# Five pieces of the first chunk's neighbour sums as split products, and norms two pairs a step

**Profiler page.** One profiled execution on the slowest core, in us unless ns is written; L12 is line 12 of the kernel. 1 busy time (PEld: TensorE's weight loads), 2 busy tenths in 40 slices (PEclk: granted clock), 3 DMA queues, 4 the chain that ended last, 5 costly groups with the idle time before them and its releaser, 6 DMA issues.

```text
span 1019.8 us, 14924 instructions
## 1 busy us (share of the span) xinstructions
PE 996.1 (98%) x5666; PEld 876.4 (86%) x5666; DVE 528.6 (52%) x1020; ACT 366.5 (36%) x610; POOL 386.5 (38%) x414
## 2 busy tenths in 40 slices
PE   6999999999999999999999999999999999999997
PEld 2478888889897888998989899998989898888897
DVE  5465666656646464434444444444444455555554
ACT  5434334343344343333333333333333333333332
POOL 0122343443452027725170715345170728433330
PEclk9999999999999999999999999999999999999999
DMA  8568868787743024431322435251322311212210
GB/s 302 158 182 244 253 207 261 235 239 236 229 144 109 1 75 147 141 98 46 106 80 86 131 113 187 61 197 51 116 78 73 110 37 48 88 58 68 62 59 31
DMA packets 56105, 131.25 MB, mean 129 GB/s; under 512 B 6016, under 2 KB 30848, under 8 KB 56032
## 3 DMA queue, kind: packets, MB, share of 16 engines
q1 hardware_dynamic: 45616, 99.46, 32.2%
q0 software_dynamic: 10416, 30.81, 8.5%
HBM read 91.98 MB, written 38.27 MB: 128 GB/s over the span
## 4 chain that ended last, share of the span: by engine, by line
PE 92%; DVE 4%; DMA 2%; ACT 1%; issue 1%; SPq 0%; DVEq 0%
PE bank L1317 44%; PE bank L1333 23%; PE bank L1237 16%; PE bank L1230 5%; PE bank L1256 2%; PE bank L1348 1%; DMA adj_raw<-adj_in 1%; DVE adj_l L860 1%; DVE zx_l L869 1%; DVE gT_l L1172 1%; PE bank L1288 1%; PE bank L1287 1%; PE bank L1272 0%; DMA x_all<-x_in 0%; ACT zx_h L700 0%
## 5 line engine op out<-in xcount | busy, mean ns | idle before, releaser
L1317 PE MATMUL bank<-xTc_h,W 128*128 128x512 f32 (+2 forms) x1488 | 457.4, 369 | 0.0
L1317 PEld LDWEIGHTS bank<-xTc_h,W 128*128 128x128 f32 x1488 | 276.7, 189 | 33.9
L1317 PE MATMUL bank<-xTc_l,W 128*128 128x512 f32 (+2 forms) x744 | 274.4, 369 | 0.0
L1134 DVE TENSOR_TENSOR g<-bank,sil 128x512 f32<-128x512 f32 (+2 forms) x186 | 116.6, 627 | 296.9 <-ACT sil L780 296.7
L1333 PE MATMUL bank<-W,gT_h 128*128 128x256 f32 x1308 | 246.4, 286 | 6.9 <-DVE gT_l L1172 6.5
L1333 PEld LDWEIGHTS bank<-W,gT_h 128*128 128x128 f32 x1308 | 210.4, 190 | 21.0 <-DVE gT_l L1172 13.0
L780 ACT ACTIVATE sil<-bank 128x512 f32<-128x512 f32 (+2 forms) x186 | 101.6, 546 | 346.7 <-PE bank L1317 346.6
L1237 PE MATMUL bank<-adj_h,xn_hl 128*128 128x512 f32 (+1 forms) x624 | 188.9, 376 | 4.4 <-DVE adj_l L860 4.4
L1333 PE MATMUL bank<-W,gT_l 128*128 128x256 f32 x654 | 185.0, 283 | 0.0
L1172 DVE TENSOR_TENSOR gT_l<-g,gT_h 128x512 fp32r<-128x512 f32 (+2 forms) x186 | 141.8, 762 | 60.9 <-ACT gT_h L784 60.2
L784 ACT ACTIVATE gT_h<-g 128x512 fp32r<-128x512 f32 (+2 forms) x186 | 108.0, 581 | 131.7 <-DVE g L1134 131.7
(11 more groups left out here) (111 smaller groups left out, 627.6 us busy)
## 6 DMA issues: line engine op xcount, KB each, us to landing
adj_raw<-adj_in SPq DMA_DIRECT2D x65, 512.0 KB, 4.1
raw_w<-experts_in SPq DMA_DIRECT2D x30, 768.0 KB, 4.4
adj_raw<-adj_in SPq DMA_DIRECT2D x26, 384.0 KB, 4.3
sorted_dram<-zrow POOLq DMA_DIRECT2D x54, 128.0 KB, 4.1
sorted_dram<-zrow POOLq DMA_DIRECT2D x20, 256.0 KB, 4.7
xt<-sorted_dram SPq DMA_DIRECT2D x8, 512.0 KB, 3.8
y_dram<-y_ring SPq DMA_DIRECT2D x8, 512.0 KB, 2.9
xt<-sorted_dram SPq DMA_DIRECT2D x8, 384.0 KB, 5.1
```

What stands on the lines that cost most here:

```text
L1134: dve.tensor_tensor(g[b][:, 0:n * P], bank[2 * b + 1][:, 0:n * P], sil[b][:, 0:n * P], ALU.mult).then_inc(s_chunk_product, 1)
L1317: mm = pe.matmul(dst[:, 0:n * P], w, moving, start=(k == 0), stop=(k == 3 * DC - 1))
```

**Old kernel.**

| what | value |
|---|---|
| median of three runs | 1021.63 us |
| the profiled execution's own time | 1021.61 us |
| its span in the trace | 1019.8 us |
| granted TensorE clock over the span | 1.00 |
| TensorE matmul (PE) busy | 996.1 us, 98% |
| VectorE (DVE) busy | 528.6 us, 52% |
| ScalarE (ACT) busy | 366.5 us, 36% |
| GpSimd (POOL) busy | 386.5 us, 38% |
| share of the chain of waits that ended last on PE | 92% |

**Task.**

```python
x = x + _L0_gnn_ref(_layernorm(x, axis=-1), adj, L0_gnn_weight, L0_gnn_bias)
x = x + _L0_ffn_ref(_layernorm(x, axis=-1)[None], gate_w, w1, w3, w2, sw1, sw3, sw2)[0]

def _layernorm(x, axis=-1, eps=1e-05):
    m = jnp.mean(x, axis=axis, keepdims=True)
    v = jnp.var(x, axis=axis, keepdims=True)
    return (x - m) / jnp.sqrt(v + eps)

def _L0_gnn_ref(inp, adj, weight, bias):
    return jnp.matmul(adj, jnp.matmul(inp, weight)) + bias     # computed here as (adj @ inp) @ weight
```

**Change tried.** The last five pieces (8 to 12) of the first chunk are no longer in `WHOLE`: for them the rows and the adjacency block are split, and each product is three matmuls. `NORMED[u]` says how many pairs are normed by the end of step u: one a step up to the third, then two a step, so that all 13 are normed by the end of step 7. Pairs 8 to 12 are split in their own step; pairs 0 and 1 are split in steps 11 and 12, and pairs 2 to 7 in the first six steps of the second chunk. Within a step the higher pair is split first.

```diff
-WHOLE = tuple(range(PIECES))
-SPLIT_STEP = {u: u + 3 for u in WHOLE}
+WHOLE = tuple(range(8))
+SPLIT_STEP = {u: PIECES - 2 + u if u < 2 else PIECES - 1 + u - 1 for u in WHOLE}
+
+NORMED = [1, 2, 3, 5, 7, 9, 11] + [PIECES] * (PIECES - 7)
...
 def rows_split_at(step):
-    return [u for u in range(PIECES) if SPLIT_STEP.get(u, u) == step]
+    return [u for u in reversed(range(PIECES)) if SPLIT_STEP.get(u, u) == step]
...
             for u in range(PIECES):
-                norm(u)
-                if u + 2 < PIECES:
-                    deviation(u + 2)
+                for v in range(NORMED[u - 1] if u else 0, NORMED[u]):
+                    norm(v)
+                    if v + 2 < PIECES:
+                        deviation(v + 2)
                 for v in rows_split_at(u):
                     high_xn(v)
                 if u not in WHOLE:
...
             for u in range(PIECES):
-                if u + 1 < PIECES:
-                    inverse(u + 1)
-                if u + 2 < PIECES:
-                    stats(u + 2)
-                    mean_var(u + 2)
+                for v in range(NORMED[u - 1] if u else 0, NORMED[u]):
+                    if v + 1 < PIECES:
+                        inverse(v + 1)
+                    if v + 2 < PIECES:
+                        stats(v + 2)
+                        mean_var(v + 2)
                 for v in rows_split_at(u):
                     low_xn(v)
                 if u not in WHOLE:
```

**Estimate beforehand.** The prediction took TensorE to bound the kernel in the first chunk and almost everywhere. It summed -4.5 us for five split pieces and +0.3 us at the chunk's end to -4.2 us: 1021.6 to 1017.4 us, range 1015.6 to 1021.0.

**Outcome.**

| | median us | lowest us | runs |
|---|---|---|---|
| before | 1022.99 | 1020.65 | 20 |
| after | 1019.67 | 1017.28 | 20 |

The account below looks back on a forecast made before the run.

Parts of the forecast that it names:

- 4.5 us for five pieces: First chunk on TensorE: five pieces go from plain, 3.62 us each, to split, 2.73 us each, saving 4.5 us.
- 0.3 us at the end of the chunk: End of first chunk on ScalarE: a rounding and a row split precede taking out the sums, adding 0.3 us.
- Feeding the split pieces: First chunk from the ninth piece: ScalarE, VectorE and loads keep up with 2.73 us a piece, so none waits.
- all norms done near 28 us: First chunk on ScalarE: at 1.61 us a step without splits, norms finish near 28 us, before the ninth piece at 37.3.
- The second chunk: Three more row splits lie in the second chunk on engines with idle time; all else moves forward.
- The strongest way to the other side: Split pieces: loads landing in 8 us instead of 4.1 make each wait about 2 us; kernel about 1027 us.

**Why the prediction of 1017.4 us, a gain of 4.2 us, was right in the outcome, and where a term was mis-sized.**

**The main cause.** The kernel became faster because TensorE, which had no wait in the first chunk, spends less time on the last five of its 13 pieces (a piece is a pair of tiles of normed rows and the adjacency block that belongs to it). In the steady state a piece in plain fp32 is eight instructions of 0.429 us, 3.43 us; the same piece with both factors split into a rounded part and a remainder, and three matmuls for each product, is twelve instructions of 0.228 us, 2.74 us. Five pieces: 5 x 0.69 = 3.45 us. The stage from the first matmul to the rounding of its sums became 3.35 us shorter (47.02 to 43.67 us), and the whole traced execution 3.1 us (1019.8 to 1016.7 us). The medians of 20 runs each differ by 3.3 us (1022.99 to 1019.67); the ratio, 0.9952 with an interval of 0.9938 to 0.9967, stands for 3.4 to 6.3 us, and at about the same clock (0.998 or more, 9 runs before and 12 after) the medians lie 3.9 us apart. The forecast was faster by 0.4%, within half a per cent at a chance of 0.72. It held, but only just: the ratio is 0.48%, and its interval reaches over the half per cent. How much of the total lies beyond the 3.35 us of the stage the runs do not resolve. That the forecast's 4.2 us lie inside the interval is in part luck, since two errors in its sum cancelled in part, as follows. The Trainium skill, in "FP8 and Floating Point Precision", section "TensorE Precision Notes", says that a true fp32 matmul takes four passes through the array. The trace agrees: a plain product takes 2 x 0.429 = 0.858 us against 0.228 for one split matmul, 3.8 times as much, and a split product needs three of those.

**The term that was too large: 4.5 us for five pieces.** The forecast divided the whole first chunk, 47.00 us, by its 104 instructions, and took the average of 0.452 us as the price of each. But the first five instructions stood 0.85 us apart and all from 12.67 us on 0.43: about 2.4 us belong to the start of TensorE and not to any piece, and no split of later pieces takes them away. Read from 16.96 us on, the weight loads of the same trace give 88 instructions in 37.77 us (to 54.73 us, where the next chunk's first weights are loaded), 0.429 each. The term should have been 3.45 us. That the slow start is TensorE's own was shown by a run with four useless matmuls ahead of the first piece: the real ones then ran at 0.43 us from the first on, and the stage was 41.56 us instead of 43.67, with the DMA engines, ScalarE and VectorE just as busy. That the missing 1.1 us were not lost to waits the trace of the kernel after shows, in which TensorE has no wait in the first chunk, and a run with three split pieces instead of five: they took 2.75 us each, the five 2.74.

**The term that did not come: 0.3 us at the end of the chunk.** The forecast had the rounding of the sums held up by a row split ahead of it on ScalarE. The order is as foreseen: the split ends at 51.78 us and the rounding starts at 51.79. But the last piece, at 38.07 + 5 x 2.737 = 51.75 us, ends almost with it, so the order costs about 0.03 us, and the gap to the next chunk's second piece was 3.05 us, against 3.11 before. The chain shows the path: a block's load is asked for when the third split piece ends, at 46.29 us, and from there come its landing, its rounding and the row split. By the forecast's sizes that is 4.1 + 1.06 + 0.62 = 5.78 us, against 5.47 us that the last two pieces take: the 0.3 us. Two sizes in it were too large: the block landed in 3.90 us, where the forecast took the median of the whole kernel (in this stretch, 34 to 52 us, the median was 3.6 us, before and after), and ScalarE began the row split 0.96 us after the block's rounding, not 1.06. Together the first term, 1.1 us too large as a gain, and this one, 0.3 us too large as a loss, made 4.2 us of the stage's 3.35.

**Feeding the split pieces.** The forecast said that ScalarE, VectorE and the loads keep up, with all norms done near 28 us. They were done at 31 us, so 3 us later than forecast but 7 us before the first split piece, and no split piece of the first chunk waited. Norming two pairs a step was not needed for that: with one pair a step the five split pieces took 13.75 us against 13.72, though ScalarE then rounded the last blocks back to back, and the last split piece had its operands only about 0.7 us before its start. Norming two pairs a step without the split products left the stage at 47.63 us, no shorter than before.

**The second chunk.** The forecast said that row splits moved there find idle time. They did: the second chunk's sums are rounded 3.66 us earlier than before, against 3.57 us for the first chunk's (55.36 to 51.79).

**The strongest way to the other side**, loads landing in 8 us, did not occur: they landed in 3.6 us in median from 34 to 52 us.

**What to carry to other kernels.**

Price an instruction from a stretch in its steady state, not by dividing a stage that holds the engine's start; here that average was 5% too high for the part, and 30% too high for the difference (4.5 us for 3.45), since a saving is the difference of two prices. Where a kernel computes in plain fp32 because its helpers are busy at the start, find the piece from which they are free and split from there. Here it cost TensorE no wait, even with one norm a step left among the splits, when ScalarE had about 3.0 us of work a step against 2.74 us of a piece. It rounded the first block to be split 6.8 us before TensorE came to it (33.94 against 40.70 us) and the fifth still 3.1 us before (48.60 against 51.65). Compare so small a gain stage by stage in the traces, as the total also carries changes of the clock and of the first load.

**What the runs showed of the hardware that was not expected.**

- TensorE starts slowly: the first instructions stood 0.85 us apart instead of 0.43, five or more of them, in every kernel traced, and the loss was 2.4 to 3.3 us from run to run. The granted clock of those windows still reads 1.00; the spacing shows it, and the weight loads, which took 0.34 us each instead of 0.19. In the run with extra matmuls all eight of those were slow, and after 0.9 us of idling the real ones were fast. The Trainium skill, in "TensorE: Matmul & The Clock Gate", section "What's actually happening", says that the idle array runs at 1.2 GHz until it has been kept busy, and then at 2.4 GHz. The factor of two in the spacing agrees.
- The clock can fall late in a kernel whose TensorE hardly waits. With the norms alone and with three split pieces the granted clock was 0.50 (1.2 of 2.4 GHz) from 840 to 850 us, in the first of them with a matmul wait of 1.0 us as the only one from 800 to 860 us, and the spans were 4 us longer than before's 1019.8. The traced executions before and after had 1.00 there. What TensorE did ahead of the fall does not tell them apart: with the norms alone it was busy for 35.00 us from 800 to 835 us and 4.02 of the next 5, with one wait of 0.98 us at 838.10; in the kernel before it was 35.00 and 3.96 us, with one wait of 0.97 us at 837.85, and the clock stayed. What decides it stays open.
- The first load of rows landed in 3.91 to 5.93 us in six executions, and the first matmul with it, from 7.96 to 9.98 us.
